# Operand order in the edge products and one comparison for four one-hots, in a two-layer graph network kernel on one core

## The chip, the cores and the metric

The kernel runs on one core of a Trainium2 chip. The metric is the device time of one execution in microseconds; the time of a kernel is the median of its runs. Engines are called TensorE (PE in the rows, with PEld its weight loads), VectorE (DVE), ScalarE (ACT), GpSimd (POOL) and SyncE (SP).

## The reference, cut to what matters

Two layers of a graph network with a mixture of experts behind each. There are 3125 nodes with 256 features (64 scalars and 64 vectors of 3) and 50000 edges, sorted by their receiving node. The change lies in the edge parts of both layers. The first one is

```python
x0, x1 = up0[snd], up1[snd]                       # rows of the sending nodes
m0e = tpw[:, 0] * x0 * sh0[:, None] + tpw[:, 3] * jnp.einsum('ecx,ex->ec', x1, sh1) * inv3
m1e = tpw[:, 1][:, :, None] * x0[:, :, None] * sh1[:, None, :] + tpw[:, 2][:, :, None] * x1 * sh0[:, None, None]
msg0 = jax.ops.segment_sum(m0e, rcv, num_segments=n)
msg1 = jax.ops.segment_sum(m1e, rcv, num_segments=n)
```

and the second layer's edge part (`_L1_gnn_ref`) forms per edge products of the same kind, weights them with a softmax and adds them up per receiving node in the same way.

## The kernel before

The program is a sequence of stages, each a block of five instruction streams (one per engine) that is left when all are through: preparation of edge records, the first edge stage (`first_edges`), nodes, first mixture, nodes, the second edge stage (`second_edges`), routed mixture. Each stream runs in the order written; semaphores tie the streams.

Edges are laid out in 416 tiles of 128 edges, so that the edges of a tile go to one bucket of 125 nodes (`P` = 125). Four tiles (`GT` = 4) are a group, and both edge stages work through 104 groups. An instruction of VectorE covers all four tiles of a group, with 128 partitions and 4 x 64, 4 x 128 or 4 x 192 elements in each; four tiles' one-hots are written by four instructions.

In the first edge stage, for group c:
- SyncE loads the group's records (`w`, named e_rec in rows: four weights of 64, the sender's number, geometry, and at column `D + 4` the receiver's lane) into one of four buffers.
- GpSimd issues four gathers (L813), one per tile. Each reads 128 sender numbers from the record tile in SBUF and fetches the rows into `x` (e_x). A buffer of four must be free: VectorE says so (`x_free`) after its two products that read `x`.
- ScalarE waits for the gathered rows, passes that on (`x_ready`), copies the geometry and forms 12 products `prod` (L847, L850).
- VectorE forms `ma` (L872, L874) and `mb` (L886, L890, L895, L900), and the one-hots `same` (L880: 1 where the lane number equals the receiver's lane, else 0). Between them it adds the sums of group c-2 from PSUM to the nodes' totals, four additions by `add_sum` (L767).
- TensorE multiplies the one-hots with the messages, two matmuls per tile into PSUM (L831, L832), which sums the edges of each receiver. It starts a group when VectorE has finished its messages; VectorE starts body c when the sums of group c-2 are done.

VectorE's loop is unrolled by four: every fourth body has the loop's turn in front. In the rows the helper `done` (a wait and a decrement, L864) appears as the releaser of VectorE's own queue. `bc(ap, n, axis)` is a view that repeats an operand n times along an axis with step 0. "Repeated in the middle" is axis 2 of four (the three vector components share one operand), "repeated inside" is the innermost axis (64 features share one number).

The second edge stage has its VectorE body at L1785 and on; L1834 is the product that the change touches, and its one-hots (L1850, with a scale in the same instruction) are left alone.

Of the kernel before, what the change touches and what calls it, by code (L numbers as in the profile page):

```python
# [11 lines left out]
ALU = mybir.AluOpType  # L12
# [4 lines left out]
N, D, C, E = 3125, 256, 64, 50000  # L17
P = 125
# [7 lines left out]
GT = 4  # L26
# [5 lines left out]
R, HID = 16, 64  # L32
UNROLL = 4
RING, LEAD, TRAIL = 6, 4, 2
NB = 13
N0 = 6
TW = 12
# [31 lines left out]
def bc(ap, n, axis):  # L69

    v = ap.unsqueeze(axis)
    shape = list(v.shape)
    shape[axis] = n
    return v.broadcast_to(shape)
# [695 lines left out]
def first_edges(nc, ctx, I, S):  # L770
    with ExitStack() as loc:
# [8 lines left out]
        same = [tb(f"same{s}", [L, GT, P]) for s in range(2)]  # L780
# [9 lines left out]
        with nc.Block() as block:  # L790
            @block.sync
            def _(sp):
                rows = S.rec[0:SLOTS * L, :].rearrange("(t p) d -> p t d", p=L)
                with sp.Fori(0, G // UNROLL) as it:
                    for c in range(UNROLL):
                        e = Turn(it, c)
                        sp.wait_ge(w_free, 1)
                        sp.sem_inc(w_free, -1)
                        sp.dma_start(w[e.slot][:, :, :], rows[:, bass.ds(e.g * GT, GT), :]).then_inc(w_in[e.slot], 16)

            @block.gpsimd
            def _(pool):
                pool.sem_inc(x_free, UNROLL)
                with pool.Fori(0, G // UNROLL) as it:
                    for c in range(UNROLL):
                        e = Turn(it, c)
                        pool.wait_ge(x_free, 1)
                        pool.sem_inc(x_free, -1)
                        pool.wait_ge(w_in[e.slot], 16)
                        pool.sem_inc(w_in[e.slot], -16)  # L810
                        idx = w[e.slot][:, :, :].bitcast(I32)
                        for j in range(GT):
                            pool.indirect_dma_start(x[e.slot][:, j, :], None, S.table1,  # L813
                                                    bass.IndirectOffsetOnAxis(idx[:, j, D:D + 1], 0)).then_inc(x_in[e.slot], 16)

            @block.tensor
            def _(pe):
                pe.sem_inc(w_free, UNROLL)
                pe.sem_inc(prod_free, 2)

                def sums(c):
                    s = c % 2
                    pe.wait_ge(msg_ready, 1)
                    pe.sem_inc(msg_ready, -1)
                    pe.sem_inc(w_free, 1)
                    pe.sem_inc(prod_free, 1)
                    pe.wait_ge(sum_free, 1)
                    pe.sem_inc(sum_free, -1)  # L828
                    for j in range(GT):
                        to = pss[s][0:P, j // 2, (j % 2) * D:(j % 2 + 1) * D]  # L830
                        nc.tensor.matmul(to, same[s][:, j, :], ma[s][:, j, C:C + D], start=True, stop=False)  # L831
                        ins = nc.tensor.matmul(to, same[s][:, j, :], mb[s][:, j, :], start=False, stop=True)  # L832
                    ins.then_inc(sum_ready, 1)
                with pe.Fori(0, G // 2) as it:
                    for c in range(2):
                        sums(c)

            @block.scalar
            def _(act):

                def body(it, c):
                    e = Turn(it, c)
                    act.wait_ge(x_in[e.slot], 16 * GT * e.use)
                    act.sem_inc(x_ready, 1)
                    act.wait_ge(prod_free, 1)
                    act.sem_inc(prod_free, -1)
                    nc.scalar.copy(S.geo[:, bass.ds(e.g * GT, GT), :], w[e.slot][:, :, D + 4:D + 9])  # L847
                    for j in range(GT):
                        for k in range(3):
                            ins = nc.scalar.activation(prod[e.two][:, j, k, :], x[e.slot][:, j, (k + 1) * C:(k + 2) * C], ACT.Copy,  # L850
                                                       scale=w[e.slot][:, j, D + 1 + k:D + 2 + k])
                    ins.then_inc(prod_ready, 1)
                with act.Fori(0, G // UNROLL) as it:
                    for c in range(UNROLL):
                        body(it, c)

            @block.vector
            def _(dve):
                TT, TS = nc.vector.tensor_tensor, nc.vector.tensor_scalar
                dve.sem_inc(sum_free, 2)  # L860

                def done(s):
                    dve.wait_ge(s, 1)
                    dve.sem_inc(s, -1)  # L864

                def body(it, c, sums=True):
                    e, b = Turn(it, c), Turn(it, c - 2)
                    ww, xx, m, v, p = w[e.slot], x[e.slot], ma[e.two], mb[e.two], prod[e.two]
                    if sums:
                        done(sum_ready)  # L870
                    done(x_ready)
                    TT(m[:, :, 0:2 * C].rearrange("p t (i c) -> p t i c", i=2), bc(xx[:, :, 0:C], 2, 2),  # L872
                       ww[:, :, 0:2 * C].rearrange("p t (i c) -> p t i c", i=2), ALU.mult).then_inc(s_a, 1)
                    TT(m[:, :, 2 * C:5 * C].rearrange("p t (k c) -> p t k c", k=3), xx[:, :, C:D].rearrange("p t (k c) -> p t k c", k=3),  # L874
                       bc(ww[:, :, 2 * C:3 * C], 3, 2), ALU.mult).then_inc(s_x, 1)
                    if sums:
                        bucket = tile_buckets(nc, S, b)
                        add_sum(nc, S.agg, pss, b, 0, bucket[0]).then_inc(s_acc, 1)
                    for j in range(GT):
                        TS(same[e.two][:, j, :], S.lanes[:, :], ww[:, j, D + 4:D + 5], None, ALU.is_equal)  # L880
                    nc.vector.tensor_copy(S.take[:, bass.ds(e.g * GT, GT)].unsqueeze(2), ww[:, :, :].bitcast(I32)[:, :, D:D + 1])
                    if sums:
                        done(s_acc)
                        add_sum(nc, S.agg, pss, b, 1, bucket[1]).then_inc(s_acc, 1)
                    done(s_a)
                    TT(v[:, :, C:D].rearrange("p t (k c) -> p t k c", k=3), bc(m[:, :, 0:C], 3, 2), bc(ww[:, :, D + 1:D + 4], C, 3), ALU.mult)  # L886
                    done(prod_ready)
                    done(s_x)
                    dve.sem_inc(x_free, 1)
                    TT(q[:, :, :], p[:, :, 0, :], p[:, :, 1, :], ALU.add).then_inc(s_q, 1)  # L890
                    if sums:
                        done(s_acc)
                        add_sum(nc, S.agg, pss, b, 2, bucket[2]).then_inc(s_acc, 1)
                    done(s_q)
                    TT(q[:, :, :], q[:, :, :], p[:, :, 2, :], ALU.add).then_inc(s_sum, 1)  # L895
                    if sums:
                        done(s_acc)
                        add_sum(nc, S.agg, pss, b, 3, bucket[3]).then_inc(s_acc, 1)
                    done(s_sum)
                    TT(v[:, :, 0:C], q[:, :, :], ww[:, :, 3 * C:D], ALU.mult).then_inc(msg_ready, 1)  # L900
                    if sums:
                        done(s_acc)
                        dve.sem_inc(sum_free, 1)

                body(0, 0, False)
                body(0, 1, False)
                with dve.Fori(0, G // UNROLL - 1) as it:
                    for c in range(2, 2 + UNROLL):
                        body(it, c)
                body(0, G - 2)  # L910
                body(0, G - 1)
                for c in range(G - 2, G):
                    b = Turn(0, c)
                    bucket = tile_buckets(nc, S, b)
                    done(sum_ready)
                    for j in range(GT):
                        add_sum(nc, S.agg, pss, b, j, bucket[j]).then_inc(s_acc, 1)
                        done(s_acc)
# [680 lines left out]
def second_edges(nc, ctx, I, S):  # L1599
    with ExitStack() as loc:  # L1600
# [18 lines left out]
        shz = tb("scaled_unit", [L, GT, 3])  # L1619
# [20 lines left out]
        with nc.Block() as block:  # L1640
# [132 lines left out]
            def _(dve):  # L1773
# [14 lines left out]
                def body(i):  # L1788
# [42 lines left out]
                        TT(x[:, :, 0:C], prod[:, :, 0, :], prod[:, :, 1, :], ALU.add).then_inc(s_y, 1)  # L1831
                    if now:
                        done(s_shz)
                        TT(u[:, :, :, :], bc(v[:, :, C:2 * C], 3, 2), bc(shz[:, :, :], C, 3), ALU.mult).then_inc(s_ush, 1)  # L1834
                    if ahead:
                        done(s_y)
                        ins = TT(x[:, :, 0:C], x[:, :, 0:C], prod[:, :, 2, :], ALU.add)
# [520 lines left out]
```

## Time and profile before

| | |
|---|---|
| median of 3 runs | 3497.3 us (3497.08 to 3502.92) |
| the profiled execution's own time | 3504.83 us |
| its span | 3503.1 us |
| mean granted clock of TensorE | 0.879 |
| first edge stage, VectorE's first products | 617.9 to 1229.0 us |
| second edge stage, L1834 | 2111.8 to 2901.6 us |

The span is the time from the first to the last instruction of the one execution that was profiled. Busy times are those of the hardware profiler.
### The profile page before, as it was taken

To read this page: it belongs to the slowest core of one execution; us is meant where nothing else is said; L and a number is where in the kernel's file an instruction comes from. 1 tells how busy PE (TensorE), PEld (TensorE's weight loads), DVE (VectorE), ACT (ScalarE), POOL (GpSimd) and SP (SyncE) were. 2 spreads that over 40 slices of the span, in tenths; PEclk is the share of its full clock that TensorE was granted. 3 is DMA by queue.
4 is the path that set the end of the run, shared out by engine and by line. 5 is a ranking of instruction groups with operands and counts; after the bars stand their busy time and mean duration, and the time that the engine had idled before them with its cause. 6 is when DMAs were issued, how large, how long until landed. Compare 5 with 4: busy or idle time off the path is not lost. (4 is left out here: it accounts for less than half of the span.)

```text
span 3503.1 us, 48442 instructions
## 1 busy us (share of the span) xinstructions
PE 2563.9 (73%) x10991; PEld 1926.6 (55%) x10992; DVE 1915.4 (55%) x5266; ACT 1401.0 (40%) x4253; POOL 1499.9 (43%) x1366
## 2 busy tenths in 40 slices
PE   1888772666677744799999839889888985466673
PEld 1444331555555533677777637777777775244442
DVE  9533321899999944312221228888888885111113
ACT  0222210555555511233333218777777772122221
POOL 4677776777777700000000016556555541500302
PEclk6899886799999966799999959999999996799987
DMA  4333333566666620400000045444444431211212
GB/s 139 109 130 128 119 116 111 176 182 177 183 182 180 171 80 0 97 1 0 0 0 0 1 153 183 117 118 124 117 118 116 119 93 28 83 39 39 72 44 84
DMA packets 186128, 344.19 MB, mean 98 GB/s; under 512 B 38128, under 2 KB 131865, under 8 KB 184735
## 3 DMA queue, kind: packets, MB, share of 16 engines
q0 software_dynamic: 79408, 220.16, 22.0%
q1 hardware_dynamic: 106589, 122.75, 11.0%
q14 instruction: 107, 0.88, 0.1%
q8 instruction: 24, 0.39, 0.0%
HBM read 247.00 MB, written 95.69 MB: 98 GB/s over the span
## 5 line engine op out<-in xcount | busy, mean ns | idle before, releaser
L1657 POOL DMA_INDIRECT e_got<-table,e_take x416 | 471.4, 1133 | 962.2 <-DVE e_take L1786 648.0
L813 POOL DMA_INDIRECT e_x<-table,e_rec x416 | 485.2, 1166 | 142.9 <-issue 106.6
L831 PE MATMUL e_pss<-e_msg_a,e_same 128*125 128x256 f32 x832 | 285.3, 428 | 250.5 <-PEq L828 250.5
L323 POOL DMA_INDIRECT edge_records<-records,put x392 | 376.2, 960 | 131.6 <-issue 95.1
L831 PEld LDWEIGHTS e_pss<-e_msg_a,e_same 128*125 128x125 f32 x832 | 166.1, 210 | 314.6 <-issue 289.1
L850 ACT ACTIVATE e_prod<-e_x,e_rec 128x64 f32<-128x64 f32 x1248 | 308.8, 333 | 0.0
L360 PE MATMUL pr_psw<-M,r 128*128 128x512 f32 x392 | 220.4, 692 | 120.6 <-PEq L357 120.6
L1290 ACT ACTIVATE m_hid<-m_psh,m_bn 128x375 f32<-128x375 f32 x320 | 178.4, 607 | 321.9 <-ACTq L1285 321.9
L1224 DVE SCALAR_TENSOR_TENSOR x_nodes<-m_pso,m_weights,x_nodes 125x256 f32 (+1 forms) x200 | 82.1, 477 | 375.4 <-DVEq L1220 375.4
L832 PE MATMUL e_pss<-e_msg_b,e_same 128*125 128x256 f32 x832 | 275.4, 416 | 0.0
L1704 PE MATMUL e_pss<-sums,e_same 128*125 128x256 f32 x832 | 256.6, 390 | 2.6 <-PEq L1701 2.4
L455 ACT ACTIVATE r<-pr_psm 128x512 f32<-128x512 f32 x147 | 87.8, 597 | 352.4 <-ACTq L454 352.4
L1705 PE MATMUL e_pss<-e_ush,e_same 128*125 128x192 f32 x832 | 205.5, 329 | 0.0
L1992 POOL DMA_INDIRECT sums<-out_by_expert,ro_slot_of_choice x25 | 30.2, 1208 | 381.7 <-DVEq L2232 253.4
L832 PEld LDWEIGHTS e_pss<-e_msg_b,e_same 128*125 128x125 f32 x832 | 174.7, 210 | 31.9
L360 PEld LDWEIGHTS pr_psw<-M,r 128*128 128x128 f32 x392 | 78.2, 215 | 200.3 <-issue 200.1
L2235 DVE TENSOR_TENSOR ro_y<-ro_ps,ro_b 128x256 f32<-128x256 f32 x64 | 27.2, 424 | 281.8 <-DVEq L2234 281.8
L1342 PE MATMUL m_psh<-m_hT,mw 128*128 128x375 f32 (+1 forms) x640 | 180.6, 436 | 0.0
L1351 PE MATMUL m_pso<-mw,m_hid 128*125 128x256 f32 x800 | 179.2, 379 | 1.5 <-PEq L1348 1.5
L1342 PE MATMUL m_psh<-m_hid,mw 128*128 128x375 f32 (+1 forms) x640 | 175.3, 426 | 0.0
L1820 DVE TENSOR_TENSOR x_nodes<-x_nodes,e_pss 125x256 f32 x416 | 169.2, 407 | 7.2 <-DVEq L1780 7.2
L767 DVE TENSOR_TENSOR sums<-sums,e_pss 125x256 f32 x416 | 170.3, 409 | 5.3 <-DVEq L864 5.3
(359 smaller groups left out, 5524.5 us busy)
## 6 DMA issues: line engine op xcount, KB each, us to landing
e_rec<-edge_records SPq DMA_DIRECT2D x104, 536.0 KB, 4.4
mw<-in_fW SPq DMA_DIRECT2D x16, 512.0 KB
ro_rows<-rows_by_expert SPq DMA_DIRECT2D x64, 128.0 KB, 2.0
out_by_expert<-ro_y SPq DMA_DIRECT2D x64, 128.0 KB, 1.7
e_x<-table,e_rec POOLq DMA_INDIRECT x416
e_got<-table,e_take POOLq DMA_INDIRECT x416
rows_by_expert<-sums SPq DMA_DIRECT2D x4, 1600.0 KB, 21.9
edge_records<-records,put POOLq DMA_INDIRECT x392, 2.5
```

The lines of the kernel that those rows point to most:

```text
L323: pool.indirect_dma_start(S.rec, bass.IndirectOffsetOnAxis(put[e.slot][:, j:j + 1], 0), rec[e.slot][:, j, :], None).then_inc(out[e.slot], 16)
L360: ins = nc.tensor.matmul(ps_w[half][:, 2 * i:2 * i + 2, :].rearrange("p t d -> p (t d)"), r[2][:, j * L:(j + 1) * L], M4[:, :, :].rearrang ...
L813: pool.indirect_dma_start(x[e.slot][:, j, :], None, S.table1, bass.IndirectOffsetOnAxis(idx[:, j, D:D + 1], 0)).then_inc(x_in[e.slot], 16)
L831: nc.tensor.matmul(to, same[s][:, j, :], ma[s][:, j, C:C + D], start=True, stop=False)
L832: ins = nc.tensor.matmul(to, same[s][:, j, :], mb[s][:, j, :], start=False, stop=True)
L850: ins = nc.scalar.activation(prod[e.two][:, j, k, :], x[e.slot][:, j, (k + 1) * C:(k + 2) * C], ACT.Copy, scale=w[e.slot][:, j, D + 1 + k: ...
L1290: ins = nc.scalar.activation(hid1[step][:, m, lo:hi], v, ACT.Relu, bias=bn[:, 2, step, k:k + 1], scale=bn[:, 0, step, k:k + 1])
L1342: ins = nc.tensor.matmul(psh[:, 2 * (m % 2) + i, 0:hi - lo], w[:, e, k, m * 128:(m + 1) * 128], src[:, k, lo:hi], start=(k == 0), stop=(k ...
L1351: ins = nc.tensor.matmul(pso[:, j // 2, (j % 2) * D:(j % 2 + 1) * D], src[:, k, j * P:(j + 1) * P], w[:, e, k, :], start=(k == 0), stop=(k ...
L1657: pool.indirect_dma_start(got[s][:, j, C:C + T2], None, S.table2, bass.IndirectOffsetOnAxis(take[s][:, j:j + 1], 0)).then_inc(got_in[s], 16)
L1704: nc.tensor.matmul(pss[s][0:P, j // 2, o:o + D], same[s][:, j, :], m[:, j, :], start=True, stop=False)
L1705: ins = nc.tensor.matmul(pss[s][0:P, j // 2, o + C:o + D], same[s][:, j, :], ush[s][:, j, :, :].rearrange("p k c -> p (k c)"), start=False ...
```

## The change

Three products exchange their two inputs, so that the operand repeated in the middle is the second. The four tensor_scalar comparisons of a group in the first edge stage become one tensor_tensor comparison over four tiles, whose inputs are the lane numbers (repeated in the middle, first input) and the four receiver lanes (repeated inside, second input). A constant `LOADS` is added that nothing uses.

```diff
+LOADS = UNROLL + 2
...
-                TT, TS = nc.vector.tensor_tensor, nc.vector.tensor_scalar
+                TT = nc.vector.tensor_tensor
...
-                    TT(m[:, :, 0:2 * C].rearrange("p t (i c) -> p t i c", i=2), bc(xx[:, :, 0:C], 2, 2),
-                       ww[:, :, 0:2 * C].rearrange("p t (i c) -> p t i c", i=2), ALU.mult).then_inc(s_a, 1)
+                    TT(m[:, :, 0:2 * C].rearrange("p t (i c) -> p t i c", i=2), ww[:, :, 0:2 * C].rearrange("p t (i c) -> p t i c", i=2),
+                       bc(xx[:, :, 0:C], 2, 2), ALU.mult).then_inc(s_a, 1)
...
-                    for j in range(GT):
-                        TS(same[e.two][:, j, :], S.lanes[:, :], ww[:, j, D + 4:D + 5], None, ALU.is_equal)
+                    TT(same[e.two][:, :, :], bc(S.lanes[:, :], GT, 1), bc(ww[:, :, D + 4], P, 2), ALU.is_equal)
...
-                    TT(v[:, :, C:D].rearrange("p t (k c) -> p t k c", k=3), bc(m[:, :, 0:C], 3, 2), bc(ww[:, :, D + 1:D + 4], C, 3), ALU.mult)
+                    TT(v[:, :, C:D].rearrange("p t (k c) -> p t k c", k=3), bc(ww[:, :, D + 1:D + 4], C, 3), bc(m[:, :, 0:C], 3, 2), ALU.mult)
...
-                        TT(u[:, :, :, :], bc(v[:, :, C:2 * C], 3, 2), bc(shz[:, :, :], C, 3), ALU.mult).then_inc(s_ush, 1)
+                        TT(u[:, :, :, :], bc(shz[:, :, :], C, 3), bc(v[:, :, C:2 * C], 3, 2), ALU.mult).then_inc(s_ush, 1)
```

## Rows read from the trace of the kernel before

**Rows 1.** The profile's page: busy us (share of the span) x instructions.
```profile
PE 2563.9 (73%) x10991; PEld 1926.6 (55%) x10992; DVE 1915.4 (55%) x5266; ACT 1401.0 (40%) x4253; POOL 1499.9 (43%) x1366
```

**Rows 2.** Windows of both edge stages: length, busy us per engine, PEclk, DMA share, GB/s.
```profile
640.00:1210.00 570.00, 400.84 (x1543) 312.88 (x1541) 539.59 (x1442) 297.31 (x1254) 451.98 (x386) 0.92 0.62 181
2120.00:2880.00 760.00, 683.17 (x3742) 577.63 (x3740) 662.16 (x2052) 574.51 (x1771) 442.12 (x388) 0.98 0.43 118
```

**Rows 3.** L872 by source (min/median/max ns), and waits from 700 to 1200 (us, times, longest).
```profile
L872 DVE TENSOR_TENSOR e_msg_a<-e_x,e_rec x104: 691/692/732, 617.9 to 1229.0; 128x512 f32<-128x512 f32 x104
...
POOL e_x L813 <- issue: 86.6, 282, 0.6
DVE e_msg_a L872 <- DVEq L864: 19.7, 37, 0.6
```

**Rows 4.** Timeline of VectorE, first edge stage: start us, duration us, instruction, [idle before].
```profile
897.51 0.69 DVE L872 TENSOR_TENSOR e_msg_a<-e_x,e_rec 128x512 f32<-128x512 f32 x1
...
903.25 0.69 DVE L872 TENSOR_TENSOR e_msg_a<-e_x,e_rec 128x512 f32<-128x512 f32 x1
903.86 0.95 DVE L874 TENSOR_TENSOR e_msg_a<-e_x,e_rec 128x768 f32<-128x768 f32 x1
904.73 0.41 DVE L767 TENSOR_TENSOR sums<-sums,e_pss 125x256 f32 x1
905.06 0.87 DVE L880 TENSOR_SCALAR e_same<-lane_numbers,e_rec 128x125 f32<-128x125 f32 x4
905.85 0.15 DVE L881 COPY source_of_slot<-e_rec 128x4 int32 x1
...
906.25 0.94 DVE L886 TENSOR_TENSOR e_msg_b<-e_msg_a,e_rec 128x768 f32<-128x768 f32 x1
907.12 0.41 DVE L890 TENSOR_TENSOR e_q<-e_prod 128x256 f32<-128x256 f32 x1
...
908.46 0.41 DVE L900 TENSOR_TENSOR e_msg_b<-e_q,e_rec 128x256 f32<-128x256 f32 x1
909.40 0.69 DVE L872 TENSOR_TENSOR e_msg_a<-e_x,e_rec 128x512 f32<-128x512 f32 x1 [0.53 <-DVEq L864]
...
915.60 0.69 DVE L872 TENSOR_TENSOR e_msg_a<-e_x,e_rec 128x512 f32<-128x512 f32 x1 [0.57 <-DVEq L864]
```

**Rows 5.** Timeline of GpSimd's gathers in the same stretch.
```profile
902.92 1.02 POOL L813 DMA_INDIRECT e_x<-table,e_rec  x1 [0.30 <-issue]
904.25 1.39 POOL L813 DMA_INDIRECT e_x<-table,e_rec  x1 [0.30 <-issue]
905.94 0.94 POOL L813 DMA_INDIRECT e_x<-table,e_rec  x1 [0.30 <-DVEq L889]
907.18 1.17 POOL L813 DMA_INDIRECT e_x<-table,e_rec  x1 [0.30 <-issue]
908.66 1.03 POOL L813 DMA_INDIRECT e_x<-table,e_rec  x1 [0.30 <-issue]
```

**Rows 6.** Timeline of TensorE, one group's sums; windows of a slow and a fast stretch.
```profile
903.76 0.67 PE L831 MATMUL e_pss<-e_msg_a,e_same 128*125 128x256 f32 x2 [2.09 <-PEq L828]
...
908.54 0.59 PE L832 MATMUL e_pss<-e_msg_b,e_same 128*125 128x256 f32 x2
...
904.30:907.70 3.40, 3.40 (x10) 2.64 (x9) 3.40 (x11) 0.83 (x4) 2.79 (x3) 0.50 0.88 239
909.50:912.90 3.40, 3.40 (x16) 2.86 (x16) 3.40 (x10) 0.89 (x5) 2.49 (x4) 1.00 0.75 210
```

**Rows 7.** VectorE's instructions grouped by line and form: busy us, mean ns | idle before.
```profile
L874 DVE TENSOR_TENSOR e_msg_a<-e_x,e_rec 128x768 f32<-128x768 f32 x104 | 99.5, 957 | 0.0
L886 DVE TENSOR_TENSOR e_msg_b<-e_msg_a,e_rec 128x768 f32<-128x768 f32 x104 | 98.4, 946 | 0.0
...
L2167 DVE TENSOR_TENSOR ro_own<-ro_iota,ro_choice 125x240 f32<-125x240 f32 x1 | 0.4, 407 | 0.1
```

**Rows 8.** Timeline of ScalarE: its first instruction for the group of 909.40.
```profile
906.87 0.21 ACT L847 COPY geometry_of_slot<-e_rec 128x20 f32 x1 [2.64 <-ACTq L846]
```

## The prediction

> **What bounds the kernel now.** I read the busy shares first: no engine is busy for more than 73% of the span, so the bound differs by stage [rows 1]. The windows of the two edge stages come next, since all edits lie in them. In the first edge stage VectorE is busy 95% of the time, TensorE 70%, at a granted clock of 0.92; in the second TensorE is busy 90% and VectorE 87% [rows 2]. Then the waits of the first stage. It is 104 bodies (one group of four tiles each) from 617.9 to 1229.0, plus one body: 611.1/103 = 5.93 us each, 617 us in all. A body without a wait takes 5.74 (897.51 to 903.25) [rows 4]. Over 500 us of it, 85 bodies, VectorE idled 19.7 us in 37 waits, all ahead of L872, the first instruction of a body [rows 3]. So the first stage is bound by VectorE's own instructions, with two companions close behind.
>
> GpSimd is the first. Its idle time is 0.3 us ahead of each gather, a fixed gap (86.6 us over 282) [rows 3]: it issues gather after gather and never waits for a free buffer. It makes exactly four per body. The reader is to see in [rows 4] and [rows 5] why. A body starts at 903.25. The gather of 904.25 starts inside L874 and lasts 1.39 us, ending at 905.64, which is 0.91 after L874 gives way to the addition at 904.73. The next, beside the addition from PSUM and the four comparisons, lasts 0.94. The one of 907.18 starts inside L890, which began at 907.12 and gives way 0.33 later at 907.45, and ends at 908.35, 0.90 later. The one of 908.66 starts inside L900 (to about 908.79) and ends at 909.69, 0.90 later. So a gather that starts beside a product of two SBUF tiles stands still until that product, or an unbroken chain of them, is over, and then takes 0.90; beside the comparisons it isn't held. The Trainium skill ("SBUF — State Buffer", section "Who interferes with whom") has the rule that a VectorE instruction with two SBUF inputs contends with a GpSimd instruction that reads SBUF; the trace agrees, by these rows.
>
> TensorE is the second. VectorE may start body c when the sums of group c-2 are done. The group that began at 903.76 ended at 909.13, 5.37 us, and VectorE began its next body at 909.40 after 0.53 idle. In that group the granted clock was 0.50 from 904.30 to 907.70, the 1.2 GHz level, after TensorE had stood idle for 2.09 us; from 909.50 on it was 1.00 [rows 6]. So of the 37 waits one kind is the loop's turn (0.57 at 915.60 [rows 4], every fourth body, 21 in 85, 12 us) and the other, 16, about 8 us, is a group of sums at the low clock.
>
> **The change, part by part.** *One comparison for four.* The four L880 take from 905.06 to 905.85, 0.79 us start to start [rows 4], 0.198 each. They go, and one product-like instruction of 4 x 125 = 500 elements comes. Its pace from rows: 256 elements take 0.33 (904.73 to 905.06), 512 take 0.61 (903.25 to 903.86), 768 take 0.87 (903.86 to 904.73, 906.25 to 907.12) [rows 4]. That is 0.27 per 256 more, so 500 cost 0.33 + 0.27 x 244/256 = 0.59. An is_equal of the same kind, one operand repeated inside and the other in the middle, is in the trace: 240 elements in 407 ns [rows 7], as long as the 256-element additions' 0.41 less 16 elements, so neither the comparison nor the repeats cost extra. Bounds: 0.57 (if the step is 0.26) and 0.62 (as dear as the 512-element product and a stall). I take 0.59: the body is 0.20 shorter, bounds 0.17 to 0.22.
>
> A rule of the Trainium skill speaks against this edit: "VectorE: DVE Perf Modes", section "The perf-mode tier table", has tensor_scalar on fp32 in SBUF at two elements a cycle and tensor_tensor at one. By it four comparisons of 125 elements would cost less than the one of 500 and the edit would lose some 0.1 us a body, an estimate from that page's cycle table. The trace disagrees: 0.198 us for 125 elements lies on the line of the one-element rate (0.33 less 131 x 0.27/256 = 0.19).
>
> *The swaps.* L872, L886 and L1834 exchange their two inputs; elements, output and order stay. The 768-element products of the trace have the repeat in the middle as second input (L874, 957 ns), and as first input with an inner repeat as second (L886, 946) [rows 7]; L1834 is of L886's form and size. If order mattered at all, the new order is the one of L874 and costs 11 ns more: 1.1 us for L886, under 1 us for L872, against as much gained at the other end. L1834 lies in the stage where VectorE also waits, at 87% busy [rows 2]. I take 0, bounds -2 and +2 us. Both inputs lay in SBUF before and after, so what GpSimd is held by stays the same here. The new constant LOADS is used nowhere: 0.
>
> *What of the 0.20 reaches the end.* In an ordinary body all of it. In a body that waits for a group of sums at the low clock none: TensorE starts when the body before it ends and takes 5.37 + 0.27, whatever VectorE does, so the shorter body only waits longer. There are 16 such in 85, so 20 in 104. The sum: (104 - 20) x 0.20 = 16.8 us. Turns of the loop keep their 0.57. The next stage starts after the block, so all that is behind moves earlier by the same amount. Bounds for the clock: if the shorter gaps between sums keep the clock up always, the 20 waits go too (they cost 6.15, 903.25 to 909.40, less 5.74, 0.4 each, 8 us) and the sum is 20.8 + 8 = 29; if there are twice as many low groups, each of the 20 new ones costs 0.4 beside the 0.20 not gained, 64 x 0.20 - 20 x 0.4 = 5.
>
> *Whether GpSimd keeps up.* The new comparison reads two SBUF tiles, so it is one more hold, and GpSimd has no spare time. Its clock has to be gone through again, in us from the body's start, with a period of 5.74 - 0.20 = 5.54. Holds: 0 to 1.48 (L872, L874), 1.81 to 2.40 (the new one), 2.80 to 4.01 (L886, L890), 4.34 to 4.67 (L895), 5.01 to 5.34 (L900). A gather held by L900 ends at 5.34 + 0.90 = 6.24; the next starts at 6.54, which is 1.00 in the next body, is held to 1.48 and ends at 2.38; the next starts at 2.68, after the new comparison is over, and ends at 3.62; the next starts at 3.92, is held to 4.01 and ends at 4.91; the next starts at 5.21 and is held to 5.34. Four gathers in 5.54 us: GpSimd follows the shorter body, since its rhythm is set by the holds and not by its own 4 x 1.25 = 5.0 us. In the body after a loop's turn the gather comes at 0.55, ends about 1.5, the next at 1.81 either slips ahead or is held to 2.40, and both then run into the hold that ends at 4.01. So the new hold costs nothing.
>
> The slack behind that: the last gather of the group of 909.40 ended at 902.92 + 1.02 = 903.94 [rows 5], and ScalarE, which waits for its data, began at 906.87 [rows 8], 2.93 later; the data were there 2.5 us before VectorE wanted them. ScalarE needs 3.1 of 5.5 us.
>
> **The forecast.** The profiled execution took 3504.8 us, 1.7 around its span of 3503.1; it lies 0.2% above the median of 3497.3. The sum is 3504.8 - 17 = 3488 for it, and 3497.3 - 17 = 3480 on the scale of the medians. A difference under 0.2%, 7 us, can't be told from none.
>
> **Rivals.** *GpSimd becomes the bound* (slower): place, the new hold of 0.59 us. For it: GpSimd has no idle time now, and the rhythm above rests on 0.28 us between 2.40 and 2.68. It decides once GpSimd falls behind by more than 2.5/104 = 0.024 us a body, as the slack is then gone before the end. If a gather were held by the whole 0.59 in each body, GpSimd would need 5.54 + 0.59 = 6.13 against today's 5.93: +0.2 x 104 = 21 us, 3518. Against it: the steps above. 7%. The skill's rule on SBUF named above is the ground of this rival.
>
> *It hides wholly* (no change): GpSimd's four gathers or late sums hold the body at 5.93, 3497. For it: TensorE's sums at the low clock already show in 16 of 85 bodies. It needs them in most. 8%.
>
> *The clock gives back more than a few us, or takes all the low groups away*: 3492 to 3468, the bounds above. 15% for outside of 12 to 23 us of gain.
>
> *Operand order is what counts*: if a middle repeat as first input were dear, L872, L886 and L1834 would gain. Their durations say no; 2 us. With 5% it is more than I see, and gains.
>
> **How the numbers follow.** 65% for a gain of 12 to 23 us, 3474 to 3485, most likely 3480; 20% for the clock's and the swaps' wider bounds, 3468 to 3492; 8% no change; 7% slower. The range of 3471 to 3491 leaves out the last two and the edges. Faster by over 0.2%: 65 + nearly all of 20, 84%; within 0.2%: 9%; slower: 7%.
>
> **What the changed profile would show.** One comparison of 128x500 x104 at about 680 ns, and L881 0.59 after its start. Bodies of 5.54, and 6.1 where sums run at the low clock. Gathers with the same pattern of 1.39, 0.94, 1.1 and 1.0 and no wait of VectorE for their data; waits ahead of the first product that grow from 19.7 us to some 23 over 85 bodies. The swapped products still at about 0.69 (L872) and 0.95 us. I am wrong if the comparison takes over 0.75, if the gathers sum to more than 5.54 per group, or if the low-clock groups are far more or fewer than one in five.

## The result, and the profile after

The changed kernel takes 3444.53 us (median of 4 runs, 3441.27 to 3450.28), the kernel before 3498.41 us beside it on the same chip (4 runs, 3497.08 to 3502.92). The ratio is 0.9846, with a 95% interval of 0.9828 to 0.9863: it is 54 us faster. The forecast was 3480 us with a range of 3471 to 3491, so the direction is right and the size is not; the gain is three times the 17 us that the sum gave.

The profiled execution has a span of 3442.7 us against 3503.1, 60.4 us less. The first edge stage, from its first L872 to its last, went from 611.1 to 599.6 us (−11.5; the instruction is L873 now). The second, from its first L1834 to its last, went from 789.8 to 749.2 us (**−40.6**). The stretch of the node networks between them gives 4.1 of the other 8, what stands behind the second 3.9. Two thirds of the gain is in a stage for which the sum had a nought.

The busy line of the changed kernel's page stands first, against [rows 1]; VectorE has 312 instructions less, three for each of 104 bodies.

```profile
PE 2535.3 (74%) x10991; PEld 1900.6 (55%) x10992; DVE 1897.6 (55%) x4954; ACT 1401.6 (41%) x4253; POOL 1494.4 (43%) x1366
```

The windows of both edge stages of the changed kernel, with the columns of [rows 2]:

```profile
640.00:1200.00 560.00, 399.41 (x1545) 311.73 (x1545) 525.70 (x1157) 299.22 (x1261) 434.58 (x388) 0.92 0.62 185
2110.00:2830.00 720.00, 668.19 (x3744) 563.53 (x3744) 663.77 (x2057) 575.37 (x1776) 450.87 (x384) 1.00 0.45 123
```

The reader is to see the second line. The same work (3744 matmuls against 3742, 2057 VectorE instructions against 2052) fits into 720 us instead of 760. TensorE is busy 93% of it instead of 90%, VectorE 92% instead of 87%. VectorE's busy time is the same (663.8 us against 662.2): what went is its idle time, 56 us instead of 98.

In the first stage, one body and the start of the next of the changed kernel's VectorE, to be laid beside [rows 4]:

```profile
903.34 0.69 DVE L873 TENSOR_TENSOR e_msg_a<-e_rec,e_x 128x512 f32<-128x512 f32 x1 [0.24 <-DVEq L865]
903.95 0.95 DVE L875 TENSOR_TENSOR e_msg_a<-e_x,e_rec 128x768 f32<-128x768 f32 x1
904.82 0.41 DVE L768 TENSOR_TENSOR sums<-sums,e_pss 125x256 f32 x1
905.15 0.67 DVE L880 TENSOR_TENSOR e_same<-lane_numbers,e_rec 128x500 f32<-128x500 f32 x1
905.74 0.16 DVE L881 COPY source_of_slot<-e_rec 128x4 int32 x1
...
909.33 0.69 DVE L873 TENSOR_TENSOR e_msg_a<-e_rec,e_x 128x512 f32<-128x512 f32 x1 [0.56 <-DVEq L865]
...
911.13 0.72 DVE L880 TENSOR_TENSOR e_same<-lane_numbers,e_rec 128x500 f32<-128x500 f32 x1
911.77 0.31 DVE L881 COPY source_of_slot<-e_rec 128x4 int32 x1
```

And GpSimd's gathers in that stretch, against [rows 5]:

```profile
904.22 1.50 POOL L814 DMA_INDIRECT e_x<-table,e_rec  x1 [0.30 <-POOLq L809]
906.03 0.94 POOL L814 DMA_INDIRECT e_x<-table,e_rec  x1 [0.30 <-issue]
907.28 0.97 POOL L814 DMA_INDIRECT e_x<-table,e_rec  x1 [0.30 <-issue]
908.58 1.00 POOL L814 DMA_INDIRECT e_x<-table,e_rec  x1 [0.33 <-issue]
...
911.14 0.95 POOL L814 DMA_INDIRECT e_x<-table,e_rec  x1 [0.30 <-issue]
```

At 905.15 the comparison gives way after 0.59, to the hundredth what the sum had. At 911.13 a gather starts with it (911.14), and it takes 0.64. Over bodies 8 to 99 the mean is 0.628 (0.787 for the four before), so 0.16 is saved in a body and not 0.20.

### The profile page after: what moved, and what is told of

It is laid out like the page before. It is cut to its first block and busy times, and to the rows that moved or that the text cites. A ratio compares the mean times of both kernels' runs of the same rounds, so it can differ in the third digit from the quotient of the medians.

```text
span 3442.7 us, 48130 instructions
## 1 busy us (share of the span) xinstructions
PE 2535.3 (74%) x10991; PEld 1900.6 (55%) x10992; DVE 1897.6 (55%) x4954; ACT 1401.6 (41%) x4253; POOL 1494.4 (43%) x1366
## 5 line engine op out<-in xcount | busy, mean ns | idle before, releaser
L1657 POOL DMA_INDIRECT e_got<-table,e_take x416 | 485.0, 1166 | 907.5 <-DVE e_take L1786 647.6
L814 POOL DMA_INDIRECT e_x<-table,e_rec x416 | 466.1, 1120 | 149.9 <-issue 111.4
```

What stands on the lines that cost most here:

```text
L1657: pool.indirect_dma_start(got[s][:, j, C:C + T2], None, S.table2, bass.IndirectOffsetOnAxis(take[s][:, j:j + 1], 0)).then_inc(got_in[s], 16)
```

## Where the 40.6 us come from: the turn of the loop in the second stage

The large groups of VectorE in the second edge stage have the same busy time in both kernels (L1834 98.8 us, L1850 114.7 us). What changed is the wait ahead of L1797, the first instruction of a body there. From the groups by line and form (busy us, mean ns | idle us before them), the kernel before:

```profile
L1797 DVE TENSOR_REDUCE e_max<-sums 128x4 f32<-128x256 f32 x104 | 43.6, 420 | 98.0 <-DVEq L1780 98.0
```

and the changed one:

```profile
L1797 DVE TENSOR_REDUCE e_max<-sums 128x4 f32<-128x256 f32 x104 | 43.6, 419 | 57.0 <-DVEq L1780 57.0
```

Those 41.0 us are the stage's gain. They are not spread out. The stage's loop holds six bodies, written out; the timeline of VectorE in the kernel before, around one turn of it:

```profile
2306.42 0.41 DVE L1820 TENSOR_TENSOR x_nodes<-x_nodes,e_pss 125x256 f32 x1
2310.24 0.42 DVE L1797 TENSOR_REDUCE e_max<-sums 128x4 f32<-128x256 f32 x1 [3.40 <-DVEq L1780]
...
2317.88 0.42 DVE L1797 TENSOR_REDUCE e_max<-sums 128x4 f32<-128x256 f32 x1 [0.83 <-DVEq L1780]
...
2325.16 0.42 DVE L1797 TENSOR_REDUCE e_max<-sums 128x4 f32<-128x256 f32 x1 [0.46 <-DVEq L1780]
```

The changed kernel at the same place in its loop:

```profile
2282.85 0.42 DVE L1797 TENSOR_REDUCE e_max<-sums 128x4 f32<-128x256 f32 x1 [0.90 <-DVEq L1780]
...
2290.12 0.42 DVE L1797 TENSOR_REDUCE e_max<-sums 128x4 f32<-128x256 f32 x1 [0.46 <-DVEq L1780]
```

Before, the six periods of L1797 in a turn are 10.16, 7.64, 7.27, 7.27, 7.22 and 7.22 us, 46.8 in all; after, 7.66, 7.27, 7.27, 7.27, 7.22 and 7.22, 43.9. That is 2.9 us a turn, and 14 turns make 40. The stall is on VectorE alone at first, and the others follow it: in the kernel before ScalarE then idles 3.29 us, to 2311.11, and TensorE 2.48, to 2314.84.

The releaser named, L1780, is the line by which VectorE's own queue waits for semaphores, and says no more than that the queue wasn't ready. What held it up stands between the loop's branch and the instruction behind it, two instructions of the queue that carry the loop's line, L1592 (duration in ns, first and last start in us). The kernel before, at the turn shown above:

```profile
L1592 DVEq COMPARE_BRANCH  x1: 63/63/63, 2307.1 to 2307.1; - x1
L1592 DVEq MOVE  x1: 36/36/36, 2309.9 to 2309.9; - x1
```

The changed kernel:

```profile
L1592 DVEq COMPARE_BRANCH  x1: 56/56/56, 2282.3 to 2282.3; - x1
L1592 DVEq MOVE  x1: 36/36/36, 2282.5 to 2282.5; - x1
```

From the end of the branch to the next instruction the queue stands still for 2.71 to 2.75 us in each of the 14 turns before, and for 0.23 to 0.25 after. What it stands still for is seen in the DMA view of 2200 to 2800 us (packets, MB, share), in the line of the queue that brings instructions. The kernel before:

```profile
q14 instruction: 64, 0.52, 0.3%
```

The changed kernel:

```profile
q14 instruction: 4, 0.03, 0.0%
```

VectorE's part of this loop is 321 instructions long, counted in the program with its waits and semaphore steps; the trace has as many from branch to branch. Its place in VectorE's stream is the only thing about it that the change alters: the written-out bodies ahead of it (eight in the first edge stage) each lost three comparisons, so it begins with instruction 1407 instead of 1431.

The Trainium skill ("Runtime: NRT & Kernel Launch", section "Instruction fetch mechanics") says that the instruction memory of most engines is refilled in blocks of 16 KiB, 256 instructions, that it holds two of them, and that a taken branch to a place outside the two has to fetch before the engine goes on. By it a loop of 321 that touches two blocks runs without fetches and one that touches three fetches in each turn; the two DMA lines above agree. The experiments below put the size of the block to the test without it.

## Experiments

Two theories stood at the start. *Place of the code*: the 24 instructions fewer move the loop, and nothing in its work matters. *Operand order*: the swapped L1834 in that stage frees something (an SBUF side that GpSimd's gathers or ScalarE want), so that VectorE waits less. A third asks whether the first stage's share is the comparison's own. "S1" and "S2" below are the lengths of the two edge stages as defined above.

### The two parts of the change by themselves

e1, the kernel before with the three swaps:

```
-TT(m[...], bc(xx[:, :, 0:C], 2, 2), ww[...], ALU.mult).then_inc(s_a, 1)
+TT(m[...], ww[...], bc(xx[:, :, 0:C], 2, 2), ALU.mult).then_inc(s_a, 1)
...
-TT(u[...], bc(v[:, :, C:2 * C], 3, 2), bc(shz[:, :, :], C, 3), ALU.mult)
+TT(u[...], bc(shz[:, :, :], C, 3), bc(v[:, :, C:2 * C], 3, 2), ALU.mult)
```

> The kernel before with the three products' inputs exchanged and the four comparisons kept. Theory P (place of the code): VectorE's second-stage loop of 321 instructions begins at instruction 1431 of its stream, as before, so each of its 14 turns still stalls, with bodies of 10.2 us and some 64 packets on the instruction queue between 2200 and 2800 us; the time is within 5 us of before. Rival O (operand order): the exchanged product of the second stage is what gained 40 us; the time is 40 us below before, and the turns take 7.7 us. In the first stage, both expect that a gather that starts beside L886 takes 1.55 us and not 2.02 if the exchange is what lets it in between L886 and L890.

e2, the kernel before with the one comparison alone:

```
-for j in range(GT):
-    TS(same[e.two][:, j, :], S.lanes[:, :], ww[:, j, D + 4:D + 5], None, ALU.is_equal)
+TT(same[e.two][:, :, :], bc(S.lanes[:, :], GT, 1), bc(ww[:, :, D + 4], P, 2), ALU.is_equal)
```

> The kernel before with the one comparison and the products as they were. It has 24 instructions fewer in VectorE's stream, as the changed kernel has, and its second-stage loop begins at instruction 1407. Theory P: the second stage has turns of 7.7 us and gains 40 us, the first stage 10 to 17, in all 50 to 57 below before. Rival O: only the first stage gains, 10 to 17 us in all.

Beside the kernel before at 3500.64 us (median of 14), e1 took 3498.61 us, ratio 0.9997 (0.9988 to 1.0007): S1 613.6, S2 789.8, 64 instruction packets. e2 took 3446.51 us, ratio 0.9846 (0.9829 to 0.9862), the whole change: S1 600.4, S2 749.4. Its line for the first instruction of the second stage's bodies (one line further up in its source):

```profile
L1796 DVE TENSOR_REDUCE e_max<-sums 128x4 f32<-128x256 f32 x104 | 43.7, 420 | 57.2 <-DVEq L1779 57.2
```

So operand order is worth nothing here, and an edit of the first stage alone shortens the second by 40 us. The theory of operand order has fallen.

### The loop moved, with nothing else changed

These kernels add instructions to VectorE's stream that do nothing (a semaphore raised and lowered by one), once, well ahead of the second edge stage; nothing of the computation changes. e3 adds 24 to the changed kernel, which puts its loop back to instruction 1431. e4 adds 72 to the kernel before, which puts it at 1503.

```
 nc.vector.memset(bd[:, :, :], 0.0).then_inc(s_bz, 1)
+for _ in range(12):            # 12: 24 instructions; 36: 72
+    dve.sem_inc(s_link, 1)
+    dve.sem_inc(s_link, -1)
 dve.wait_ge(s_w, 16 * 11)
```

> The changed kernel with 24 semaphore instructions without effect added to VectorE's stream behind the first edge stage, where it waits for weights; the second-stage loop begins at 1431 again, as before. Theory P: turns of 10.2 us and the instruction queue's 64 packets are back, 40 us above the changed kernel. Rival O: the time of the changed kernel within 3 us.

> The kernel before with 72 such instructions at the same place; its second-stage loop begins at 1503. Theory P: a loop of 321 instructions stalls at its turn only when it touches three blocks of 256, which it does for starts in a stretch of 64, so 72 more instructions carry it past that stretch: turns of 7.7 us, 40 us below before. Rival O: the time of before or up to 4 us more for the added instructions.

e3 took 3488.66 us, ratio to before 0.9969 (0.9953 to 0.9986): S1 597.6, S2 789.4, 14 turns with periods of 10.14 to 10.18. Its group line and its instruction queue from 2200 to 2800 us are those of the kernel before:

```profile
L1800 DVE TENSOR_REDUCE e_max<-sums 128x4 f32<-128x256 f32 x104 | 43.7, 420 | 97.3 <-DVEq L1783 97.3
```

```profile
q14 instruction: 63, 0.52, 0.2%
```

e4, the kernel before and 72 instructions more, took 3460.71 us, ratio 0.9894 (0.9877 to 0.9911): S1 613.2, S2 750.0. Its two lines are those of the changed kernel:

```profile
L1800 DVE TENSOR_REDUCE e_max<-sums 128x4 f32<-128x256 f32 x104 | 43.7, 420 | 58.7 <-DVEq L1783 58.7
```

```profile
q14 instruction: 2, 0.02, 0.0%
```

This shows the cause from both sides: the change's gain in the second stage is taken away by 24 idle instructions and given to the kernel before by 72. What is left to the comparison itself is e3's 12 us (3500.64 less 3488.66).

### Where the edges of the blocks lie

If a loop of 321 is free of fetches in two blocks and pays in three, then the starts that pay form one stretch, 320 less the size of a block long, that ends at an edge. The same lines with 8 and 16 instructions in the changed kernel (starts 1415, 1423) and with 48 and 56 in the kernel before (1479, 1487); one run each, beside one of the kernel before at 3500.82 us.

> The changed kernel with 8 semaphore instructions without effect in VectorE's stream behind the first edge stage; the second-stage loop begins at 1415. The theory of three blocks: 321 instructions in blocks of 256 touch a third block for 64 starts in a row, and the first of these lies above 1407 and at or below 1431. If it is at or below 1415, this run and the next have turns of 10.2 us, and the starts at 1479 and 1487 have short ones; if it is from 1416 to 1423, the four runs at 1415, 1423, 1479 and 1487 are short, long, long, short; if it is from 1424 on, short, short, long, long. The rival, that each start has its own luck (an alignment of some few instructions), would give another pattern of the four, as long ones at 1415 beside long ones at 1487.

> As the run with 8, with 16: start at 1423. Long turns (10.2 us, 64 packets on the instruction queue from 2200 to 2800 us) or short ones (7.7 us, 2 to 4 packets) by the same rule; a start in between does not exist.

> The kernel before with 48 such instructions: start at 1479. Three blocks: long turns exactly if 1415 has short ones.

> The kernel before with 56: start at 1487. Three blocks: long turns exactly if 1423 has short ones.

| kernel | start of the loop | us | S2 | idle ahead of the body's first instruction | instruction packets, 2200 to 2800 |
|---|---|---|---|---|---|
| changed | 1407 | 3444.53 | 749.2 | 57.0 | 4 |
| e5 | 1415 | 3452.51 | 749.3 | 57.4 | 4 |
| e6 | 1423 | 3448.33 | 751.7 | 58.3 | 3 |
| before | 1431 | 3498.41 | 789.8 | 98.0 | 64 |
| e3 | 1431 | 3488.66 | 789.4 | 97.3 | 63 |
| e7 | 1479 | 3523.40 | 817.8 | 95.7 | 62 |
| e8 | 1487 | 3542.17 | 826.7 | 134.3 | 60 |
| e9 (below) | 1495 | 3449.99 | 750.9 | 56.8 | 3 |
| e4 | 1503 | 3460.71 | 750.0 | 58.7 | 2 |

In the order 1415, 1423, 1479, 1487 the turns are short, short, long, long, which is the pattern of three blocks with the first start that pays from 1424 on. By the times the stretch that pays begins between 1424 and 1431 and ends between 1487 and 1494. It is 57 to 71 starts long, so a block is 249 to 263 instructions by the runs alone; the Trainium skill's 256 (the section named above) lies in that.

The traces place one edge exactly. Besides the stall at the branch (2.5 to 2.6 us more than in the changed kernel, in the median turn) VectorE's queue stands still once more in a turn: ahead of the loop's 58th instruction in the kernel before, e1 and e3 (0.4 us), of its 10th in e7 (2.1 us) and of its 2nd in e8 (3.0 us). With starts of 1431, 1479 and 1487 that is instruction 1488 each time. So 1488 begins a block and 1487 is the last start that pays; the stretch is 57 to 64 starts long and a block 256 to 263 instructions. It also orders the sizes of the stall: the further behind the branch the edge lies, the less the queue stands still at it. In e7 (periods of 10.13 to 10.43 at the turn and 8.97 to 9.88 in the next body, against 7.66 and 7.27) it shows ahead of another instruction:

```profile
2314.86 0.42 DVE L1800 TENSOR_REDUCE e_max<-sums 128x4 f32<-128x256 f32 x1 [3.48 <-DVEq L1783]
...
2317.23 0.17 DVE L1807 TENSOR_SCALAR e_neg_max<-e_max 128x4 f32<-128x4 f32 x1 [1.76 <-DVEq L1783]
```

At 1487, one instruction ahead of the edge, both fall into one wait of about twice the size (14 turns with periods of 12.66 to 13.61 against 7.66), as in this part of e8's timeline:

```profile
2307.51 0.42 DVE L1800 TENSOR_REDUCE e_max<-sums 128x4 f32<-128x256 f32 x1 [0.46 <-DVEq L1783]
2320.39 0.42 DVE L1800 TENSOR_REDUCE e_max<-sums 128x4 f32<-128x256 f32 x1 [6.12 <-DVEq L1783]
```

e7 and e8 are worse than the kernel before by 23 and 41 us, although they compute the same with the same instructions.

### The first stage: place of its loop, and order of the comparison's inputs

In the first stage too a gap changed with the kernel. From a body's last product to the next body's first it is 0.54 us where no sums are late and the loop doesn't turn; ahead of the last of the loop's four bodies it is 0.66 in the changed kernel. e9 adds 88 idle instructions to the changed kernel ahead of this stage (its loop begins at 698 instead of 610, the second's at 1495). e10 exchanges the inputs of the new comparison.

```
+for _ in range(44):            # e9
+    dve.sem_inc(s_link, 1)
+    dve.sem_inc(s_link, -1)
 dve.wait_ge(s_cp, 3)
...
-TT(same[e.two][:, :, :], bc(S.lanes[:, :], GT, 1), bc(ww[:, :, D + 4], P, 2), ALU.is_equal)
+TT(same[e.two][:, :, :], bc(ww[:, :, D + 4], P, 2), bc(S.lanes[:, :], GT, 1), ALU.is_equal)   # e10
```

> The changed kernel with 88 semaphore instructions without effect ahead of the first edge stage: its loop begins at 698 in place of 610, that of the second stage at 1495, past the long stretch. In the first stage of the changed kernel one body in four has 0.66 us from its last product to the next body's first, where the others have 0.54. If this is a matter of the code's place too, the 0.66 moves to another body or goes, and the first stage changes by at most 104/4 x 0.12 = 3 us; if it is a matter of the instructions, it stays where it is. Either way the whole is within 5 us of the changed kernel, plus what 88 instructions cost where nothing hides them.

> The changed kernel with the comparison's inputs exchanged, so that the lane numbers (repeated in the middle) are second, as in the products. If operand order does nothing, the comparison still takes 0.59 us start to start, 0.64 where a gather starts with it, and the time is that of the changed kernel within 3 us. If the second input is what a gather blocks, the 0.64 changes.

Beside the kernel before at 3502.01 us (median of 7), e9 took 3449.99 us, ratio 0.9845 (0.9819 to 0.9871), with S1 597.6; e10 3448.53 us, ratio 0.9846 (0.9825 to 0.9868), S1 597.4. Neither can be told from the changed kernel. e10's comparison takes 706 ns against 703, and its start to start stays at 0.628: the order of its inputs is worth nothing. The 0.12 us of each fourth body go with e9. The two semaphore waits at the head of that body lie 0.23 us apart in 25 turns of 25 in all six kernels with one comparison whose first loop begins at 610, and 0.11 apart in all 25 of e9. So this is a matter of the loop's place as well; why a place costs 0.12 there, without any packet of instructions, isn't known. S1 is no shorter for it in e9 (597.6 against e10's 597.4).

S1 over the twelve profiles is a steadier measure of the comparison than the one pair. With the four comparisons it was 611.1, 613.6, 613.2, 613.1 and 613.0; with the one it was 599.6, 600.4, 597.6, 597.7, 599.1, 597.6 and 597.4. The means are 612.8 and 598.5: 14.3 us. With the 40.6 of the second stage that is 54.9, and the medians differ by 54.

## Why the prediction was wrong, step by step

**The step that failed is "The next stage starts after the block, so all that is behind moves earlier by the same amount",** which lets every later stage keep its length. With it stands the 0 for L1834, the sum's only term in the second edge stage. For L1834's own operands 0 is what e1 measured; as all that the second stage was to change by, it missed 40.6 of 60.4 us. The edit was priced by the instructions that it takes from where it stands, and the loop behind it in VectorE's stream by nothing, though it moves by 24. The windows of [rows 2] had the sign in them (VectorE 87% busy and TensorE 90% in a stage where nothing else is near full), and I read "also waits" as waits for data. The question "for what?" would have shown a wait of 3.40 us ahead of every sixth L1797, at the turn of a loop of six, with five packets of instructions in each turn. Its sign and size would still have needed the place of the blocks' edges, which only runs gave: 1431 is among the first eight starts of the stretch that pays, so 24 instructions fewer leave it and 24 more would not have.

**One comparison for four: right in kind, mis-sized.** The term was 0.20 us a body, with bounds of 0.17 and 0.22, and measured 0.16. The instruction is as forecast when undisturbed (0.59 start to start at 905.15, with a mean duration of 703 ns where 680 was forecast); beside a gather that starts with it, it is 0.64, past the upper bound of 0.62. 104 bodies by 0.16 are 16.6 us. Against that the mean gap between bodies 8 and 99 grew from 0.711 to 0.757 us, 4.7 over 103 bodies, which leaves the pair's 11.5. Some 3 of the 4.7 are the 0.12 ahead of every fourth body, a matter of place again. S1 shows 14.3 by the means and e3 shows 12 us of the whole time, where the forecast had 16.8. So the term was 2.5 to 5 us too large. The loss of some 0.1 us a body, which the prediction worked out against the edit and didn't take, did not come either.

**Bodies that wait for sums at the low clock.** The share held: of the 76 bodies that don't follow a turn, 17 begin after more than 0.45 us idle before and 16 after, and the granted clock over the stage is 0.92 in both. The waits ahead of the first product grew more than forecast, from 19.7 us in 37 to this, both from 700 to 1200, where I had put some 23:

```profile
DVE e_msg_a L873 <- DVEq L865: 26.7, 61, 0.8
```

The waits that came are not those of the low clock. They are short, of 0.19 to 0.28 us, as the one at 903.34 above: 30 of the 76 bodies have one, where 2 had before.

**GpSimd keeps up: it does, in nearly the rhythm forecast.** VectorE never waited for a gather in this stage, and ScalarE began 2.0 to 3.6 us after a group's last gather (bodies 8 to 99). The forecast pattern of 1.39, 0.94, 1.1 and 1.0 became 1.50, 0.94, 0.97 and 1.00 in the rows above. The holds go by the same rule: the gather of 904.22 ends at 905.72, 0.90 after L875 gives way at 904.82, and that of 908.58 ends at 909.58, 0.90 after L900 does at 908.68. The new comparison holds hardly any: of the 75 gathers that start within one, 74 start with it, as that of 911.14, and take 0.94 or 0.95; the one that starts 0.34 behind its start takes 1.15. So the new hold costs nothing, as forecast; what the meeting costs is the 0.05 by which the comparison is longer then, which the sum didn't have. One row was misread on the way: the gather of 905.94 in [rows 5] starts after the four comparisons are over (905.85) and ahead of L886. That comparisons don't hold a gather follows from the one of 904.25 instead, whose last 0.91 us run beside the addition and the comparisons.

**The swaps** are 0: 0.9997 (0.9988 to 1.0007) in e1. L1834 has a mean of 950 ns in both kernels and L886 946 ns, as in [rows 7]; L873 has 692 ns against 693.

**The rivals.** None of them was this. GpSimd didn't become the bound, and nothing hid the gain. The rival "operand order is what counts" pointed at an instruction of the second stage, and e1 finds it worth nothing. The bound of a clock that gives everything back (3468 us) was passed by 23 us for a cause that isn't the clock: the mean granted clock rose from 0.879 to 0.894, but e1 had 0.893 at S2 789.8.

**What stays open.** The last 8 us of the pair's spans are within the spread: over the twelve profiles the stretch between the edge stages takes 878.5 to 882.8 us and what stands behind the second 591.5 to 604.8, in no order that goes with the kernels. In the changed kernel a gather that starts within L886 often ends 0.90 after L886, where it ended 0.90 after L890 before; the cause isn't known, and it isn't the swap, as e2 has it and e1 hasn't. Nor do the runs show what the queue does in the 2.7 us of a branch that has to fetch, beyond the packet that starts after 1.00.

## What to carry to other kernels

An edit that adds or removes instructions moves every loop behind it in that engine's stream. Before pricing it, look for a wait that comes back with the period of an unrolled loop and for packets on the instruction queue there; a loop longer than one block of instructions and shorter than two (here 321, with blocks of some 256; no other length was tried in the stretch that pays) can lose or gain some us a turn by its place alone (here 40 us of 3500, more than twice what the edit itself was worth). And before believing that a small edit works, put as many idle instructions back as it took away, and see whether the gain is still there.

## What the runs showed of the hardware that I had not expected

- A loop of 321 instructions on VectorE costs 2.9 us more a turn when its start lies 57 instructions ahead of a block's edge, so that its end just touches a third block, 4.9 when it lies 9 ahead, and 5.5 when it lies 1 ahead (S2 of the kernel before, e7 and e8 less that of the changed kernel, by 14 turns).
- The fetches don't crowd the data: they are 0.3% of the DMA engines' time (64 packets, 0.52 MB in 600 us). The stall is on one engine, at one place of its loop, and other engines idle only behind it.
- One run of e9 took 5750.35 us, where its three others took 3446.09 to 3450.21. Nothing here explains it. The median of 3449.99 counts it; that of the other three is 3449.77.
- A turn of this loop costs VectorE some 0.4 us even where nothing is fetched: 7.66 us against 7.22 to 7.27 for the other bodies.
- 72 idle instructions, once, cost nothing that can be measured: e4's S2 of 750.0 is that of the changed kernel, and its S1 of 613.2 that of the kernel before.
